# A new order of the same operations on four engines, and 24 filling matmuls in place of 11

## What was changed

Every engine calls the same helpers with the same arguments in another order, and TensorE calls `keep_busy` six times with 4 each in place of once with 11; its matmuls now write bank A2. The diff shortened: the filling, TensorE's list up to the second round of the feed-forward part, GpSimd's list, and the parts of ScalarE's and VectorE's lists for the front and around the third tile's norm.

```diff
@@ -396,53 +396,53 @@
             constants_in_place()
             inverse_std(0)
             inverse_std(1)
-            row_127()
             turned_keys(0)
             value_rows(0)
+            value_rows(1)
+            row_127()
             turned_keys(1)
-            value_rows(1)
-            few_columns()
             turned_queries(0, 0)
             turned_queries(0, 1)
+            few_columns()
             even_rows()
-            low_gu(0)
-            turned_queries(1, 0)
-            turned_queries(1, 1)
             rows_127()
             normalise(0)
+            turned_queries(1, 0)
             normalise(1)
-            low_gu(1)
+            turned_queries(1, 1)
             normalise(2)
             ln2(0)
+            normalise(3)
+            low_gu(0)
+            f_low(0)
             ln2(1)
-            f_low(0)
-            normalise(3)
+            low_gu(1)
+            normalise(4)
             low_gu(2)
-            f_low(1)
             low_gu(3)
-            normalise(4)
             low_gu(4)
             normalise(5)
+            ln2(2)
+            f_low(1)
             normalise(6)
             normalise(7)
-            gated_down()
             mix_sum(0, 2)
-            ln2(2)
-            f_low(2)
             mix_sum(0, 3)
             mix_sum(0, 4)
             ln2(3)
+            f_low(2)
             f_low(3)
             mix_sum(1, 2)
             mix_sum(1, 3)
             mix_sum(1, 4)
-            add_ffn(0)
             mix_sum(2, 2)
             mix_sum(2, 3)
             mix_sum(2, 4)
+            mix_sum(3, 2)
+            add_ffn(0)
             add_ffn(1)
-            mix_sum(3, 2)
             mix_sum(3, 3)
+            gated_down()
             add_ffn(2)
 
         @block.tensor
@@ -457,7 +457,7 @@
             def keep_busy(n):
                 pe.wait_ge(S["zero_done"], 1)
                 for _ in range(n):
-                    pe.matmul(ps[:, FR + 1, :], zero16[:, 0:P], zero16[:, 0:512], start=True, stop=True)
+                    pe.matmul(ps[:, A2, :], zero16[:, 0:P], zero16[:, 0:512], start=True, stop=True)
 
             def modulation_attention():
 
@@ -788,108 +788,113 @@
                 if hi == 3:
                     ins.then_inc(S["d_out_ps"], 1)
 
-            keep_busy(11)
+            keep_busy(4)
+            keep_busy(4)
+            keep_busy(4)
+            keep_busy(4)
             modulation_attention()
-            modulation_attention_T()
             to_features(0)
             to_features(1)
+            modulation_attention_T()
+            keep_busy(4)
+            keep_busy(4)
+            project_k(0)
+            project_k(1)
             means(0)
             means(1)
-            project_k(0)
-            project_k(1)
             project_q(0, 0)
+            keys_T(0)
             pool_k()
-            keys_T(0)
-            project_v(0)
-            project_v(1)
             keys_T(1)
             project_q(0, 1)
             pool_turned()
+            query_127()
+            turn_back()
+            queries_T(0, 0)
+            query_127_T()
+            modulation_late()
+            queries_T(0, 1)
+            scores(0)
+            project_v(0)
+            project_v(1)
+            modulation_late_T()
+            score_difference()
+            scores(1)
             few_values()
-            modulation_late()
-            queries_T(0, 0)
-            turn_back()
-            query_127()
-            modulation_late_T()
-            queries_T(0, 1)
             project_q(1, 0)
-            scores(0)
-            query_127_T()
-            scores(1)
+            scores(2)
             project_q(1, 1)
-            scores(2)
-            score_difference()
+            first_rows()
+            scores(3)
+            probs_T(0)
+            spread_rows()
+            late_probs(0, 0)
+            probs_T(1)
             queries_T(1, 0)
             queries_T(1, 1)
-            probs_T(0)
-            first_rows()
-            scores(3)
-            probs_T(1)
-            spread_rows()
-            late_probs(0, 0)
+            scores(4)
+            probs_T(2)
             values(0, 0)
-            probs_T(2)
-            scores(4)
+            probs_T(3)
             f_features(0)
+            late_probs(0, 1)
             f_logits(0)
-            f_chunk(0, 0)
-            probs_T(3)
-            late_probs(0, 1)
-            f_chunk(0, 1)
-            f_coefT(0)
             values(0, 1)
             scores(5)
-            f_weights(0)
-            f_features(1)
+            f_chunk(0, 0)
+            f_coefT(0)
             project_out(0, 0)
             project_out(0, 1)
+            f_weights(0)
             scores(6)
+            f_features(1)
+            f_chunk(0, 1)
+            f_logits(1)
+            f_chunk(0, 2)
...
@@ -1045,69 +1050,69 @@
             modulation_rows()
             hidden(0)
             hidden(1)
+            keys_in_rows(0)
+            keys_in_rows(1)
             hidden_means(0)
             hidden_means(1)
-            keys_in_rows(0)
-            keys_in_rows(1)
-            queries_in_rows(0, 0)
             keys_out(0)
             keys_out(1)
+            queries_in_rows(0, 0)
             queries_in_rows(0, 1)
+            rows_of_127()
+            queries_out(0, 0)
+            queries_out(0, 1)
+            late_modulation_rows()
+            exps(0)
             values_out()
-            late_modulation_rows()
-            queries_out(0, 0)
-            rows_of_127()
-            queries_out(0, 1)
             high_gu(0)
-            exps(0)
-            queries_in_rows(1, 0)
-            queries_in_rows(1, 1)
+            exps_127()
             exps(1)
             high_gu(1)
-            exps_127()
+            queries_in_rows(1, 0)
+            exps(2)
+            queries_in_rows(1, 1)
+            rows_out()
+            probs_out(0)
+            exps(3)
             queries_out(1, 0)
-            probs_out(0)
-            exps(2)
             queries_out(1, 1)
-            rows_out()
-            exps(3)
+            probs_out(2)
             f_scaled(0)
             attended(0, 0)
             f_hidden(0)
-            probs_out(2)
             exps(4)
             f_router_logits(0)
+            attended(0, 1)
             f_route(0)
-            f_tanh(0, 0)
+            high_gu(2)
+            f_coefT(0)
             f_scaled(1)
-            high_gu(2)
-            attended(0, 1)
-            f_tanh(0, 1)
-            f_coefT(0)
...
@@ -1408,90 +1413,90 @@
                 ve.wait_ge(S["x_done"], i)
                 ve.tensor_tensor(x[:, n, :], x[:, n, :], ps[:, AO, 0:D], ALU.add).then_inc(S["x_done"], 1)
 
+            mixing()
+            condition()
             constants_in_place()
-            condition()
             statistics(0)
-            query_scales()
-            mixing()
             normed(0, 0)
             normed(0, 1)
             modulate()
             statistics(1)
             normed(1, 0)
             normed(1, 1)
+            tables()
             rotate_k(0)
             rotate_k(1)
+            pooled_parts()
+            query_scales()
+            rotate_q(0, 0)
+            pooled_keys()
+            rotate_q(0, 1)
             hidden_sums(0)
             hidden_sums(1)
-            pooled_parts()
-            pooled_keys()
-            rotate_q(0, 0)
-            tables()
             difference_turned()
-            rotate_q(0, 1)
-            pooled_values()
+            product_127()
+            maxima(0)
             gate_values()
-            modulate_late()
-            maxima(0)
-            product_127()
-            maxima(1)
             minima_127()
             inverse_sums(0)
+            modulate_late()
+            maxima(1)
+            pooled_values()
+            inverse_sums(1)
             softmax_127()
+            maxima(2)
             rotate_q(1, 0)
             rotate_q(1, 1)
-            inverse_sums(1)
-            maxima(2)
+            inverse_sums(2)
+            maxima(3)
+            add_first(0)
+            f_norm(0)
             probs_out(1)
             late_sums(0, 0)
-            maxima(3)
-            inverse_sums(2)
-            add_first(0)
-            f_norm(0)
-            late_rows(0, 0)
             inverse_sums(3)
             add_first(1)
             f_norm(1)
             maxima(4)
             probs_out(3)
+            late_rows(0, 0)
+            late_sums(0, 1)
             f_top4(0)
-            late_sums(0, 1)
+            late_rows(0, 1)
             f_coefficients(0)
             maxima(5)
             inverse_sums(4)
-            late_rows(0, 1)
+            inverse_sums(5)
+            f_weights(0)
+            add_attention(0)
             f_chunk(0, 0)
-            f_weights(0)
-            inverse_sums(5)
             maxima(6)
+            f_norm(2)
             f_chunk(0, 1)
+            f_chunk(0, 2)
             f_top4(1)
-            add_attention(0)
```

(119 more changed lines are left out.)

## The program it belongs to

```python
mod = (silu(c) @ wmod).reshape(16, 6, 1, 256)
sa, ca, ga, sb, cb, gb = ...                     # ga, gb: sign kept, size at least 0.25
h = layernorm(x) * (1 + ca) + sa
x = x + ga * attention(h)     # 16 query heads, 4 key heads, 256 tokens; the first 128 keys
                              # pooled to 2, the last 128 whole; rotary half; softmax; @ Wo
h = layernorm(x) * (1 + cb) + sb
x = x + gb * ffn(h)
# ffn: router softmax over 128 experts, top 4; each expert is a mix of 8 silu(gate)*up blocks
#      of 128 features, then w_down; plus a shared silu(gate)*up of 256 features
```

## Where the time went without the edit

| what | before |
|---|---|
| three timed runs | 158.72, 149.66, 157.24 us |
| median of them | 157.24 us |
| the profiled execution | 150.29 us |
| its span on the slowest core | 148.5 us (all cores 145.8 to 148.5) |
| TensorE busy | 111.4 us, 75% |
| VectorE, ScalarE, GpSimd busy | 65.5, 54.5, 50.6 us |
| chain that ended last | TensorE 50%, GpSimd 14%, VectorE 13%, issue 11% |

### Its profile

The page is one execution under the profiler, slowest core; times in us unless marked ns, Lnnn a source line. Parts: engine busy times, 40 slices in busy tenths (PEclk is TensorE's granted clock), DMA queues, the critical chain, the costliest instruction groups (busy, mean ns, idle before and its releaser), DMA issues.

```text
span 148.5 us, 1830 instructions; the slowest of 8 cores (145.8 to 148.5 us)
## 1 busy us (share of the span) xinstructions
PE 111.4 (75%) x556; PEld 75.9 (51%) x556; DVE 65.5 (44%) x225; ACT 54.5 (37%) x175; POOL 50.6 (34%) x82
## 2 busy tenths in 40 slices
PE   6645999986618963499499249925689979899963
PEld 2135766644215522375377137414566848688831
DVE  1371142656172072506503497030480295985751
ACT  4022522475523833625742804305122116332220
POOL 3022250236028522420555442092330022735310
PEclk9975589999985699659959855796869999999999
DMA  5799999935000000000000000000000000011002
GB/s 75 200 256 286 363 279 342 342 147 134 8 0 2 0 4 0 2 0 0 0 0 0 4 0 0 0 0 0 0 2 0 4 0 2 0 35 35 0 0 71
DMA packets 4417, 9.64 MB, mean 65 GB/s; under 512 B 436, under 2 KB 2104, under 8 KB 4280
## 3 DMA queue, kind: packets, MB, share of 16 engines
q1 hardware_dynamic: 4408, 9.53, 21.5%
HBM read 9.00 MB, written 0.53 MB: 64 GB/s over the span
## 4 chain that ended last, share of the span: by engine, by line
PE 50%; POOL 14%; DVE 13%; issue 11%; ACT 6%; DMA 4%; SPq 1%; POOLq 0%; DVEq 0%; ACTq 0%
PE ps L708 6%; PE ps L613 5%; PE ps L453 5%; DMA wmod<-in_mod 4%; PE ps L455 4%; PE ps L454 4%; PE ps L669 3%; PE ps L787 3%; POOL probs L352 3%; PE ps L653 3%; PE ps L514 2%; POOL qrot L330 2%; ACT probs L963 2%; POOL wgu_l L321 2%; PE ps L648 1%
## 5 line engine op out<-in xcount | busy, mean ns | idle before, releaser
L453 PE MATMUL ps<-wgu_h,fh 128*128 128x512 f32 x40 | 19.3, 484 | 3.0 <-DVE wmod L1388 2.7
L455 PE MATMUL ps<-wgu_h,fl 128*128 128x512 f32 x40 | 17.7, 441 | 0.0
L454 PE MATMUL ps<-wgu_l,fh 128*128 128x512 f32 x40 | 17.6, 440 | 0.0
L321 POOL TENSOR_TENSOR wgu_l<-wgu_in,wgu_h 128x1024 fp32r<-128x1024 f32 x5 | 11.7, 2346 | 12.3 <-ACT wgu_h L993 12.3
L963 ACT ACTIVATE probs<-ps,nmax 128x130 f32<-128x130 f32 x32 | 11.4, 373 | 10.3 <-DVE nmax L1295 10.3
L1035 ACT ACTIVATE wmod<-ps 128x256 f32<-128x256 f32 x20 | 7.6, 381 | 18.4 <-PE ps L455 18.3
L352 POOL TENSOR_TENSOR probs<-probs,rinv 128x520 f32<-128x520 f32 x8 | 8.4, 1054 | 12.1 <-DVE rinv L1301 12.1
L1309 DVE COPY pT<-ps 128x512 f32<-128x512 f32 x4 | 2.8, 692 | 19.4 <-PE ps L669 19.3
L453 PEld LDWEIGHTS ps<-wgu_h,fh 128*128 128x128 f32 x40 | 8.5, 212 | 5.5 <-DVE wmod L1388 3.5
L669 PE MATMUL ps<-small,probs 128*128 128x128 f32 x32 | 6.5, 337 | 5.7 <-POOL probs L352 5.7
L1378 DVE SCALAR_TENSOR_TENSOR wmod<-wmod,ps 128x256 f32<-128x256 f32 x20 | 8.3, 416 | 5.3 <-ACT wmod L1035 4.9
(11 more groups left out here) (192 smaller groups left out, 214.9 us busy)
## 6 DMA issues: line engine op xcount, KB each, us to landing
wgu_in<-in_wgu SPq DMA_DIRECT2D x5, 512.0 KB, 17.2
wq<-in_q SPq DMA_DIRECT2D x2, 512.0 KB, 11.0
wmod<-in_mod SPq DMA_DIRECT2D x1, 1024.0 KB, 13.2
wo<-in_wo SPq DMA_DIRECT2D x2, 512.0 KB, 16.3
x<-in_x SPq DMA_DIRECT2D x2, 256.0 KB, 6.1
wmod<-in_mod SPq DMA_DIRECT2D x1, 512.0 KB, 6.5
gates<-gates_rows SPq DMA_DIRECT2D x2, 256.0 KB, 3.8
out<-x SPq DMA_DIRECT2D x4, 128.0 KB, 1.7
```

The lines of the kernel that those rows point to most:

```text
L321: gp.tensor_tensor(wgu_l[:, k], wgu_f[:, k], wgu_h[:, k].bitcast(F32), ALU.subtract).then_inc(S["gu_lo"], 1)
L453: pe.matmul(out_, lh, rh, start=start, stop=False)
L454: pe.matmul(out_, lh, rl, start=False, stop=False)
L455: return pe.matmul(out_, ll, rh, start=False, stop=stop)
```

## Forecast, written ahead of the run

TensorE waits on weights and layer norm in front, and on other engines' queue order in the middle. 149.7 + 0.5 - 4.4 - 1.0 + 0.5 = 145.3 us; predicted 145.5 us, between 141.5 and 152 us.

## On the chip

Run time went down by 28.5%.

The new order with its filling ran in 106.87 and 106.72 us, where the kernel before took 149.66 and 149.21 us: a ratio of 0.7147, 95% interval 0.7095 to 0.7198, so 28.5% less time. These eight-core programs run slower in some executions, with a lower granted clock on some cores, and the ratios leave those out: 158.72 and 157.24 us of before, and 108.53 and 109.01 us of after (two or three cores at 0.984).

What follows compares the result with a forecast made beforehand.

Steps and rivals of the forecast that it cites:

- Its picture of the middle: Softmax rounds and routed FFN: TensorE trades work with the other engines, and one engine's place in its queue decides what arrives last.
- The single move that was priced: Middle, GpSimd: third token tile's norm put ahead of the last two normalisations, gated down product at the end; minus 4.4 us.
- one guessed term of half a microsecond net: VectorE's and ScalarE's new orders start earlier chunks, minus 1 us by estimate; new waits are charged 0.5 us.
- nearly always busy: TensorE from about 102 us on: claimed to have almost no idle time.
- The front was charged with 0.5 us: Front: five more starting fills delay the first real matmul about 0.2 us; plus 0.5 us counted for the front.
- the eight filling matmuls ahead of the keys: Front, TensorE: two filling groups ahead of the key projections add 8 x 0.44 = 3.5 us.
- Its own 14.3 us: Front: key projections' time from 10.5 us plus 3.5 of filling and 0.3 for the modulation's transpose, against 14.54 us before.
- The way to the other side that the prediction named: Fills or keys push queries 2 us; earlier FFN chunks before last softmax rounds cost 4 us beyond the norm's gain; near 153.5 us.

## Afterwards

### Why the prediction was wrong

The prediction was 145.5 us within 141.5 to 152 us, faster with a chance of 0.60. The kernel took 106.8 us. The direction was right, but of some 43 us gained the prediction had a reason for 4.4. Its picture of the middle, that an engine's place in its own list decides what arrives last, was right; it was priced at one place only.

The cause of the outcome is the order of calls, not the filling. With the new order and the old eleven filling matmuls the kernel took 0.720 of the time of before; with the whole change 0.715. With the filling changed alone, cores at an undisturbed clock were 2.4 us shorter. With the new order only behind the third round of scores the kernel gained 28.6 us; with the new order and filling only up to there (the front) it gained 7.8 us; 6.5 us more came only with both.

**The single move that was priced was priced well.** The prediction saw that GpSimd took up the third tile's norm 11.5 us late, behind two normalisations and the product for the gated down weights, and that TensorE then stood idle for 4.42 us; it counted minus 4.4 us. Made alone in the old order, this move gave 5.6 us. The 1.2 us on top are in line with the clock: behind this idle time the granted clock had fallen to 0.50, and without it it stayed at 1.00. What the prediction did not see is that GpSimd was not busy for most of these 11.5 us. It was idle for 6.9 of them, 5.16 in front of the last round's normalisation, whose sums were not there yet:

```profile
96.21 1.05 POOL L352 TENSOR_TENSOR probs<-probs,rinv 128x520 f32<-128x520 f32 x1 [5.16 <-DVE rinv L1301]
```

The norm, whose statistics were ready at 88.29 us, stood behind a call that was itself waiting. It needed nothing from that call; with the norm moved ahead of it, GpSimd took the statistics up at once.

**The step that failed is "VectorE's and ScalarE's new orders start earlier chunks too; I add 1 us for that, an estimate, and charge 0.5 us for new waits".** The whole rest of the new order went into one guessed term of half a microsecond net. It was worth some 30 us, the front not counted (42.9 - 7.8 - 5.6). The idle time that pointed to it was in the trace. TensorE stood idle for 37.1 us of the span, 17.2 of them in the one stretch of 57.6 us from the fifth round of scores to the last values. Six stops make up 16.7 of those. One is the 4.42 us in front of the transpose of the norm that was priced. The others are, in this order, for the residual sum of the first tile, for its modulated rows, for its expert weights, for a normalisation, and for a free chunk bank:

```profile
60.34 0.41 PE L722 MATMUL ps<-small,xh 128*128 128x128 f32 x2 [3.17 <-DVE x L1331]
61.71 1.22 PE L730 MATMUL ps<-wr,hf 128*128 128x128 f32 x4 [0.96 <-ACT hf L1010]
...
73.80 0.41 PE L722 MATMUL ps<-small,xh 128*128 128x128 f32 x2 [1.70 <-DVE w L1368]
...
87.26 1.12 PE L669 MATMUL ps<-small,probs 128*128 128x128 f32 x4 [4.61 <-POOL probs L352]
...
108.16 0.50 PE L453 MATMUL ps<-wgu_h,fh 128*128 128x512 f32 x1 [1.81 <-DVE wmod L1388]
```

In the new kernel that stretch has 1.5 us of idle time. The last of these stops lies behind 102 us, from where on the prediction called TensorE nearly always busy; it was busy for 39.4 of the 46.5 us that were left.

One of the others shows the mechanism. This is the chain of waits of the kernel before from 81 to 88 us (start, duration, engine, output tile, line):

```profile
81.33 1.52 ACT probs L963 x8
82.84 0.94 ACT wgu_h L993
83.79 0.07 issue
83.85 2.34 POOL wgu_l L321
86.19 1.02 POOL probs L352
87.22 0.04 issue
87.26 1.13 PE ps L669 x4
```

The normalisation of a softmax round needed nothing from the rounding of the feed-forward weights. It stood behind it in GpSimd's list, and that in turn behind ScalarE's list, and TensorE, whose next call was the transpose of this round, had no work for 4.61 us. In the new order GpSimd still does 7.32 us of this rounding in one piece, ahead of a normalisation. But TensorE's list now has four feed-forward chunks (24 matmuls, 0.23 us apart at the upper level) between the seventh round of scores and that transpose, and no stop stands in front of it. The normalisation still comes late; by the trace, its lateness now lies behind work that was ready.

**The clock was not in the sum at all.** The kernel before had a granted clock of 0.76 in that stretch; the clock fell after idle time (at 84 to 86 us, for one, where TensorE had nothing to do from 82.7 to 87.3 us, it was on its way from 1.00 to 0.50 and stayed there to 94 us). The new order took away the idle time and the clock stayed at 1.00, with no filling in that stretch: its matmuls took 29.4 us instead of 40.4. The Trainium skill, "TensorE: Matmul & The Clock Gate", section "HAM oscillation — how this bites in real kernels", describes this in a kernel that waits for loads: gaps between bursts of matmuls throttle the engine again, and each burst begins slow. The trace here agrees, with the other engines in place of the loads. As a cause by itself the clock is the smaller one: with the front's filling changed and 98 more filling matmuls in the gaps of the old order, cores at a granted clock of 1.00 took 137.5 us against 147.35, 9.9 us of the 43. Clock and idle time can't be added up as two separate gains: in the old order part of the slow work stood ahead of other waits, while TensorE in the new one is busy 90% of the time, and slow matmuls would lengthen it (this is argued: no run held the new order at the lower level).

**The front was charged with 0.5 us and gained.** The prediction let the eight filling matmuls ahead of the keys run at 0.44 us each, 3.5 us in all; they took 1.89 us, 0.22 us apart once the clock was up, and the keys came at 10.85 us, not 14.3. It took the cost of filling from rows at the lower level and did not ask which level the filling would bring. Its own 14.3 us put the keys 0.2 us earlier than before, so the 0.5 us charged did not follow from it either. The third round of scores ended 9.2 us earlier in the whole change; the new front alone, filling and order together, made the kernel 7.8 us faster.

The way to the other side that the prediction named, chunks ahead of the last softmax rounds costing 4 us, is what the new order does, and no such cost showed: these chunks ran while the rounds' exponentials and normalisations were under way. Its sum did not come out either: 2 and 4 us on 149.7 us are 155.7 us, not 153.5.

What stays open: the six stops were not each undone by themselves, only one was. That the other five return their own idle time too is read from the traces (17.2 us of idle time, then 1.5), not from separate runs. Which engine's new list gave how much is open too: the lists were changed together in every run but that of the one move. How far the 98 filling matmuls themselves delayed the old order was not measured either, so 9.9 us is what holding the clock gave with that delay in it.

### What to carry to other kernels

When a change reorders whole lists, do not price the one wait that you can explain; sum all idle time of the limiting engine by stretch (here 37.1 of 148.5 us, 17.2 in one stretch), see which of it has independent work on hand, and take that as a first size of the possible gain, leaving out stretches that are already packed (the last 34 us, unchanged here). Then look at the granted clock in the same stretches: where it is low behind idle time, the matmuls there get shorter as well. In a list of calls, work that nobody waits for soon (weight rounding, a product for the last tile) belongs where its engine is free, and independent matmuls belong right after the call that starts a long chain on the other engines.

### What the hardware showed that I had not expected

- A third level of the clock, 0.81, came up in kernels with the old order, whole or in part. With 98 filling matmuls in its gaps, TensorE of a profiled core was granted 0.81 from about 18 us to the end, and in all five runs two cores or more, in three of them whole dies, were held so (146.1 us against 137.5 us on the others). With the front's filling alone changed, a core of the held die was granted 0.81 from 20 to 30 us, and in all six runs the four cores of one die, in two runs two more, had a mean clock near 0.76. The kernel before had a held die too, in one of the seven runs beside these six. The new order, with TensorE 90% busy and the same 24 filling matmuls, kept a mean of 1.00 or 0.98 on all cores in four runs. The Trainium skill, "TensorE: Matmul & The Clock Gate", section "Seeing it yourself", tells of a peak-current limiter that takes a whole die to 13/16 of the clock (0.81). The level agrees with the rows; the reach does so in part, as in two of the five runs only two cores of a die were held while its other two kept 1.00. By that note all-zero operands do not trip it. Here matmuls on zeros were what was added to the old order, beside the same real ones, when it came on in every run. What sets it off in one order and not in the other no run here shows.
- The granted clock of the first 5 us is not to be read alone. It shows 1.00 there in both kernels, but the eleven filling matmuls of before came 0.44 us apart (0.61 to 0.63 us each), as at the lower level, and the later ones of after 0.22 us apart (0.38 us each).
- Twenty-six microseconds of idle time on TensorE went (37.1 to 10.7) without one engine's work getting less: VectorE, ScalarE and GpSimd were each busy for the same time within 1.1 us.
